# Layer 2's skewed read of a head's rows by place: four transfers of 32 partitions and 160 columns in place of two of 64 and 192

**Profile.** How to read it: one execution, slowest core, us unless ns; L and a number is a source line. 1 busy time by engine, 2 the same in 40 slices (tenths; PEclk the granted TensorE clock), 3 DMA queues, 4 the chain that set the end, 5 groups by cost and what they waited for, 6 DMA issues and landing times. The chain is left out here.

```text
span 484.6 us, 8578 instructions; the slowest of 8 cores (473.1 to 484.6 us)
## 1 busy us (share of the span) xinstructions
PE 421.6 (87%) x2958; PEld 299.5 (62%) x2958; DVE 321.1 (66%) x806; ACT 264.9 (55%) x663; POOL 70.5 (15%) x138
## 2 busy tenths in 40 slices
PE   3899999999999978989674878889958999999994
PEld 2466757776779557988352655656734666777543
DVE  2489898999874736688675867887342766772117
ACT  3455677686666556564234856788622422215770
POOL 2114335235221102211350000000010000000000
PEclk9999999999999989899898879999995999999999
DMA  5976000000000290000269899999578470000000
GB/s 132 235 181 175 23 22 3 22 24 22 1 23 23 64 262 2 1 0 1 44 202 231 184 228 261 262 281 275 126 216 288 123 119 1 1 1 6 1 0 23
DMA packets 66904, 49.53 MB, mean 102 GB/s; under 512 B 7271, under 2 KB 62619, under 8 KB 66715
## 3 DMA queue, kind: packets, MB, share of 16 engines
q1 hardware_dynamic: 65806, 48.19, 39.0%
q10 hardware_dynamic: 864, 0.79, 0.5%
q0 software_dynamic: 192, 0.01, 0.0%
HBM read 30.81 MB, written 18.09 MB: 101 GB/s over the span
## 5 line engine op out<-in xcount | busy, mean ns | idle before, releaser
L1766 ACT ACTIVATE c_prob<-c_pS,c_low 128x128 f32<-128x128 f32 (+1 forms) x64 | 34.8, 544 | 19.7 <-DVE c_low L1670 19.4
L2277 ACT ACTIVATE d_hid<-d_pX 128x512 f32<-128x512 f32 x32 | 18.9, 600 | 43.8 <-PE d_pX L2347 43.8
L1880 PE MATMUL c_pT<-c_ident,c_prob 128*128 128x128 f32 x160 | 30.8, 293 | 2.8 <-ACT c_probT L1773 2.2
L2347 PE MATMUL d_pX<-d_xnT,wup 128*128 128x512 f32 x64 | 31.7, 608 | 0.3 <-ACT d_hid L2277 0.3
L2358 PE MATMUL d_pX<-d_wdown,d_hid 128*128 128x128 f32 x224 | 29.6, 279 | 0.0
L1026 PE MATMUL a_pG<-a_projected,a_wg 128*128 128x512 f32 x48 | 25.5, 614 | 3.5 <-DVE a_act_in L532 3.4
L2358 PEld LDWEIGHTS d_pX<-d_wdown,d_hid 128*128 128x128 f32 x224 | 27.0, 192 | 1.9 <-issue 1.0
L1874 PE MATMUL c_pS<-k_terms,q_terms 128*128 128x128 bf16 (+1 forms) x64 | 20.6, 327 | 5.8 <-ACT c_prob L1766 5.5
L2296 ACT ACTIVATE d_probT<-d_pX 128x512 f32<-128x512 f32 (+1 forms) x48 | 20.9, 570 | 8.4 <-PE d_pX L2391 5.0
L757 ACT ACTIVATE a_prob<-a_pS,a_low 128x128 f32<-128x128 f32 (+3 forms) x32 | 16.9, 529 | 15.4 <-DVE a_low L544 15.4
L1033 PE MATMUL a_pU<-a_projected,a_wu 128*128 128x512 f32 x48 | 24.8, 599 | 0.1
(11 more groups left out here) (450 smaller groups left out, 1125.7 us busy)
## 6 DMA issues: line engine op xcount, KB each, us to landing
band_dram<-c_prob SPq DMA_DIRECT2D x32, 192.0 KB, 4.6
c_rel<-rel_dram SPq DMA_DIRECT2D x26, 192.0 KB, 5.2
rel_dram<-c_by_place SPq DMA_DIRECT2D x16, 256.0 KB, 5.6
c_band<-band_dram SPq DMA_DIRECT2D x16, 256.0 KB, 4.8
x_all<-x SPq DMA_DIRECT2D x8, 256.0 KB, 5.2
rel_dram<-a_beside SPq DMA_DIRECT2D x8, 256.0 KB, 4.0
ln_rows<-a_ln SPq DMA_DIRECT2D x8, 256.0 KB, 2.4
wup<-L_upT SPq DMA_DIRECT2D x8, 256.0 KB, 6.4
```

Source lines behind the costliest of these rows:

```text
L1766: act.activation(prob[:, h % 3, at_prob(n):at_prob(n) + k_of(n)], pS[:, n % SB, 0:k_of(n)], ACT.Exp, bias=low[:, n:n + 1], scale=-1.0, acc ...
L1880: last = pe.transpose(pT[:, bank_of["item", n], u * P:(u + 1) * P], prob[:, n // NT % 3, at_prob(n) + u * P:at_prob(n) + (u + 1) * P], ide ...
L2277: act.activation(hid[:, e % 2, c, :], up_bank(n), ACT.Gelu).then_inc(hid_made.sem, 1)
L2347: pe.matmul(up_bank(n), wup[:, e, c * P:(c + 1) * P], xnT[:, :], start=True, stop=True).then_inc(up_ready.sem, 1)
```

**Starting point.**

- time, median of 3 (lowest to highest): 487.45 us (485.93 to 518.64)
- profiled execution, its own time: 486.79 us
- span of its slowest core (all: 473.1 to 484.6): 484.6 us
- busy: TensorE, VectorE, ScalarE, GpSimd: 87%, 66%, 55%, 15%
- main DMA queue: 65806 packets, 48.19 MB, 39.0% of 16 engines' span

**Computes.**

```python
qkv = x @ w_attn
q, k, v = split into heads, each (B, H, T, d)
idx = jnp.arange(T)
rel = jnp.tril(idx[:, None] - idx[None, :])
rk, rv = embk[rel], embv[rel]            # embk, embv: (128, d)
att = einsum('bhtd,bhsd->bhts', q, k) * scale + einsum('bhtd,tsd->bhts', q, rk)
att = softmax(where(causal, att, -inf))
y = einsum('bhts,bhsd->bhtd', att, v) + einsum('bhts,tsd->bhtd', att, rv)
return y.transpose(0, 2, 1, 3).reshape(B, T, C) @ w_proj
```

**Modification.** Windows of the skewed read are cut by `P // parts` partitions. A window of partitions a to b reads columns a to a + 128 + (b - a). With two parts this is 64 partitions and 192 columns, with four 32 partitions and 160 columns. The band store keeps two parts. For the first three heads, where all 256 columns are read, the cut is by tile: one tile for each of four transfers instead of two tiles for each of two. The event that counts the parts of a read goes by four.

```diff
-        def windows():
-
-            return (slice(0, P // 2), slice(0, W - P // 2)), (slice(P // 2, P), slice(P // 2, W))
+        def windows(parts=2):
+
+            some = P // parts
+            return [(slice(n * some, (n + 1) * some), slice(n * some, n * some + P + some)) for n in range(parts)]
...
-        WINDOWS = len(windows())
+        WINDOWS, QUARTERS = 2, 4
         by_slot = lambda n, of=1: [Event(m, f"{n}{slot}", 16 * of) for slot in range(SLOTS)]
-        rel_sent, rel_read = by_slot("rel_sent"), by_slot("rel_read", WINDOWS)
+        rel_sent, rel_read = by_slot("rel_sent"), by_slot("rel_read", QUARTERS)
...
                     if h < 3:
-                        for tiles in (slice(0, NT // 2), slice(NT // 2, NT)):
+                        for tiles in [slice(t, t + 1) for t in range(QUARTERS)]:
                             sp.dma_start(rel[:, h % 3, tiles, :], by_distance(h, tiles=tiles)).then_inc(rel_read[h % SLOTS].sem, 16)
                     else:
-                        for rows, cols in windows():
+                        for rows, cols in windows(QUARTERS):
                             sp.dma_start(rel[rows, h % 3, :, cols], by_distance(h, rows=rows, cols=cols)).then_inc(rel_read[h % SLOTS].sem, 16)
```

**Predicted.** The prediction took the DMA engines, busy nearly throughout layer 2, as the tightest thing. From 486.8 us it took 2 for smaller reads and added 2 for late turns, 0.5 and 0.5: near 488 us, between 483 and 495.

**After the run.** Change in run time: +0.71%.

The changed kernel took 489.64 us (median; 486.94 at the lowest), the kernel before 487.47 us beside it. The ratio is 1.0071, 95% interval 1.0046 to 1.0095: about 3.4 us slower, and within 2%. In some executions, whatever the kernel, some cores show a lower granted TensorE clock and the time is some per cent longer; those executions and cores are left out of every comparison here.

The account below looks back on a forecast made before the run.

Parts of the forecast that it names:

- The added queue time: On SyncE's queue, two more issues for each head, at 0.6 to 0.9 us each, add some 1.2 us a turn.
- Late turns: Some five late turns of SyncE can't hide the new issues: 4 us, slack takes perhaps half, so 2 us slower.
- the gain: Skewed reads of heads 3 to 15: 64 KB less each, 0.28 us; seven or eight waiting heads gain about 2 us.
- Long issues of the early turns: SyncE's early turns, over 5 us: issues look held back by full rings, so these turns can hide the new issues.
- Half a microsecond: First three heads get four issues for two; head 0 waits for its read and starts about 0.5 us later.
- some tenths from completions: Skewed reads: an issue's extra completion may add some tenths of a microsecond, entered as 0.5 us in the sum.
- The strongest way to the other side: Rings' limit doesn't stretch early issues; SyncE delays all 13 heads by 0.8 us: 497 us; slower by over 2%, chance 0.06.

**Why the prediction was right, and where a term of it was not.**

Main cause: the read of each head is issued in four parts instead of two on SyncE's queue, which had too few pauses to take them. Reads hold that queue 31.7 us in place of 21.3 us on the slowest core (heads 3 to 15, summed from its timeline). Over twelve turns, in the mean of the cores, the issues of the reads took 9.9 us more and the gaps between issues 1.6 us more; pauses that shrank gave back 5.6 us and shorter issues of other transfers 2.1 us; the turns grew by the rest, 3.7 us. Each later issue moves back, and VectorE waits 12.0 us for the skewed rows in place of 6.0 (mean of the cores). The kernel is 3.4 us slower, ratio 1.0071. That queue time alone can do this is shown by holding the queue and leaving the transfers alone: with SyncE idling 2.9 us a turn the kernel before took 5.1% longer, and VectorE's wait rose to 35.5 us; eight transfers a head, which hold the queue 3.0 us a turn longer, gave 6.4% and 35.4 us. At the size of the change itself the proof is weaker: a hold of 0.6 us a turn gave a ratio of 1.0036 (1.0003 to 1.0070), which agrees in sign and leaves room for a small share of the DMA engines.

- The forecast of 488 us and no change that matters, in a range of 483 to 495, held: 489.64 us. The lean to slower was right; its size, 1.0 us by the sum, was under a third of the measured 3.4 us.
- The added queue time was named as the cost, and it is. It was put at 1.2 us a turn for two issues at today's price. Measured were 0.8 us: (31.7 - 21.3) / 13. An issue for 32 partitions takes 0.42 us at the least on that core and not 0.59. The band read behind them took 0.38 us in place of 0.54, which gave 0.16 us back.
- Late turns were to lose 4 us in all, half of it taken by slack. The last five turns with a store lost 2.5 us, 24.2 to 26.7, near the 2 us forecast. The reads' issues there took 4.1 us more, and pauses over 0.2 us fell from 2.9 to 0.5 us (means of the cores).
- The step that failed is the gain. 64 KB fewer a head were priced at 0.28 us each by the mean rate of 234 GB/s, 2 us for the heads that wait. No such gain appeared: from a head's first issue to its last landing it took 6.3 us after 6.4, as what the smaller transfers won was lost by issuing four. The first five of the ten turns lost 1.3 us instead (26.8 to 28.1). Four transfers with the old 192 columns made VectorE wait 12.1 us, no longer than with 160 columns (12.0), and took 1.0038 times the time before (1.0003 to 1.0073), below the change's 1.0071, so the old bytes made nothing slower.
- Long issues of the early turns were read as held back by full rings, able to hide the new ones. Half right: those turns lost 0.26 us each against 0.50 us of the late ones. In these five the reads' issues took 4.1 us more and the others 2.0 us less, so half was hidden in that way. With the queue held 2.9 us a turn, the issues of the same two reads take 592 to 607 ns on the slowest core, where they took up to 1626 ns. That supports the reading that others hold an issue back; no run shows the rings themselves.
- Half a microsecond was expected from the first three heads, some tenths from completions. With those heads read as before, the ratio was 1.0065 against 1.0071, no difference that can be measured. The completions are in the page (512 more packets under 512 B); their cost was not isolated.
- The strongest way to the other side, every one of 13 heads 0.8 us later and 497 us, did not come: turns lost 0.26 to 0.50 us, since two more issues cost 0.8 us and not 1.2, and pauses and shorter issues of other transfers took up most of that.
- The costs summed to 3.0 us and 3.4 were measured, but not term by term: 2 us of late turns came as 2.5, the first five of the ten turns cost 1.3 us that stood nowhere in the sum, and the 1 us for the first heads and the completions was not found by itself. That the costs agree so well is in part luck, and the range of 12 us would have covered a good deal else.

The Trainium skill, "DMA: Bandwidth & Descriptors", section "Issuing engines are not separate DMA queues", says that issuing from several engines saves only the sequencer's time, "which is usually small relative to the DMA itself". Here the trace differs on the small part: four issues of 0.53 us (median) are 2.1 us beside a median landing of 4.8 us on the slowest core, and one queue carries eight issues a turn.

What stays open: whether fewer bytes are worth anything once the queue has room. One whole transfer (512 KB, one issue) gave 484.43 us in its one comparable execution, between 483.29 and 486.02 us of the kernel before, and no interval. Its trace leans to yes: on the four cores that can be compared VectorE waited 9.1 us for the skewed rows in place of 6.7, though the reads held the queue only 10.6 us in place of 20.2. How much of the 3.4 us the DMA engines add themselves is open too. Moving two of the four reads to another engine's queue was not tried.

**What to carry to other kernels.**

Before a transfer is split to save bytes, add up the issue times of its queue over one turn and set them beside the turn: at 4.0 of 4.4 us there was no room for two more issues of 0.4 us. One turn can mislead: over twelve turns this queue still had 8.8 us of pauses, and the sum over a stage says more. A DMA that reads as almost fully busy does not prove that bytes are the limit. Holding the issuing engine with waits already satisfied is a cheap way to price a microsecond of its queue, if the hold is long enough: the short one of 0.6 us was partly offset by shorter issues and drowned in the spread.

**What the runs showed of the hardware.**

- An issue's price fell with the partitions of the transfer, not in proportion: on the slowest cores a median of 592 ns for 64 partitions x 4 tiles with the queue held 2.9 us a turn, and at the least 417 ns for 32 (309 ns on another core) and 303 ns for 16, with medians of 529 and 427 ns. A transfer of 128 partitions x 4 tiles x 128 columns, the store of places, took 0.36 us at the least, less than one of 64 partitions x 192 columns.
- Each transfer more brought 16 small packets more (512 for 32). The Trainium skill, "DMA: Bandwidth & Descriptors", section "Why a DMA increments its semaphore by 16 and not by 1", states that each engine that takes part ends its share with a write of its own to the semaphore; this count agrees.
- A satisfied wait on SyncE costs about 0.03 us: 96 of them held it for 2.9 us a turn.
- Time on an issuing queue doesn't simply add up. Reads that held it 9.9 us longer over twelve turns shortened the other issues by 2.1 us; one read a head in place of two cut the reads' hold from 20.2 to 10.6 us (heads 3 to 15, mean of four cores), and all issues together fell by only 2.6 us (twelve turns, 49.0 to 46.4 us).
